# Relational graph layers: a window's row sums issued ahead of the key sums of the next part

### Which function is being tuned?

```python
def _rgcn_conv(x, src, dst, edge_type, edge_weight, W, root, bias):
    xj = x[src]
    m = jnp.zeros((xj.shape[0], W.shape[2]), dtype=x.dtype)
    for r in range(W.shape[0]):                    # 4 relations
        mask = (edge_type == r).astype(x.dtype)[:, None]
        m = m + mask * (xj @ W[r])
    m = m * edge_weight[:, None]
    out = jax.ops.segment_sum(m, dst, num_segments=x.shape[0])
    return out + x @ root + bias
...
h = jax.nn.relu(_rgcn_conv(x, src, dst, edge_type, ew, W1, root1, b1))
h = _rgcn_conv(h, src, dst, edge_type, ew, W2, root2, b2)
```

### What was edited?

In the loop of `summed_parts`, and in the steps behind it, `close_window` of part i-2 is now issued directly behind `pick` of part i, and `key_sums` of part i-1 comes last in the step. Nothing else differs: the same matmuls, waits and signals, in another order on TensorE.

```diff
                 with pe.Fori(0, (LATE - 2) // DEPTH) as c4:
                     for r in range(DEPTH):
                         pick(d, Step(c4, r + 2))
+                        close_window(d, Step(c4, r))
                         key_sums(d, Step(c4, r + 1))
-                        close_window(d, Step(c4, r))
                 for i in range(LATE, PARTS + 2):
                     if i < PARTS:
                         pick(d, Step(0, i))
+                    close_window(d, Step(0, i - 2))
                     if i <= PARTS:
                         key_sums(d, Step(0, i - 1))
-                    close_window(d, Step(0, i - 2))
                     late(i)
```

### What did one profiled run look like?

The page is one execution under the profiler, slowest core; times in us unless marked ns, Lnnn a source line. Parts: engine busy times, 40 slices in busy tenths (PEclk is TensorE's granted clock), DMA queues, the critical chain, the costliest instruction groups (busy, mean ns, idle before and its releaser), DMA issues.

```text
span 2312.2 us, 87464 instructions
## 1 busy us (share of the span) xinstructions
PE 2053.0 (89%) x32260; PEld 1500.0 (65%) x32260; DVE 1936.8 (84%) x5691; ACT 1087.3 (47%) x2584; POOL 602.5 (26%) x629
## 2 busy tenths in 40 slices
PE   7589999999799997698988589999998889999994
PEld 6446666666444445354545238999997369999983
DVE  7699999996889996787877858999997279999986
ACT  0167777774000001000001557777775557777765
POOL 1101111110000000000000215666663046666660
PEclk9769999999899998799999699999999999999996
DMA  3024443336788884577771353334342523333332
GB/s 103 23 98 196 195 182 169 159 170 262 271 285 281 279 280 144 164 249 236 245 250 45 109 181 94 98 99 105 99 103 75 215 81 97 105 100 99 103 94 61
DMA packets 120384, 358.57 MB, mean 155 GB/s; under 512 B 44306, under 2 KB 52220, under 8 KB 118492
## 3 DMA queue, kind: packets, MB, share of 16 engines
q1 hardware_dynamic: 93340, 319.81, 40.8%
q0 software_dynamic: 17008, 35.29, 6.4%
q10 hardware_dynamic: 9936, 2.13, 0.5%
HBM read 247.47 MB, written 109.70 MB: 154 GB/s over the span
## 4 chain that ended last, share of the span: by engine, by line
PE 58%; DVE 26%; issue 11%; DVEq 2%; ACT 2%; POOL 0%; ACTq 0%; DMA 0%; POOLq 0%
PE pa L2115 12%; PE pc L1893 11%; PE pa L1878 10%; DVE kept L1444 9%; PE pb L1905 5%; PE pb L1912 4%; PE pw L1878 3%; PE pw L1983 2%; PE pb L1983 2%; DVE kept L1439 2%; PE pa L2055 2%; PE pw L2101 2%; DVE kept L1530 1%; DVE kept L1519 1%; DVE kept L1539 1%
## 5 line engine op out<-in xcount | busy, mean ns | idle before, releaser
L730 POOL DMA_INDIRECT kept<-rel_table,kept x512 | 502.8, 982 | 462.4 <-DMA kept<-rec_dram 309.0
L2115 PE MATMUL pa<-big,g 128*128 128x448 f16 x2744 | 548.1, 357 | 4.8 <-issue 4.8
L2115 PEld LDWEIGHTS pa<-big,g 128*128 128x128 f16 x2744 | 264.9, 99 | 239.7 <-issue 16.5
L801 ACT ACTIVATE pa<-pa,kept 128x128 f32<-128x128 f32 x1024 | 278.7, 349 | 243.9 <-PE pa L1878 242.2
L1444 DVE TENSOR_SCALAR kept<-iota,kept 128x196 f16<-128x196 f16 x1568 | 317.3, 272 | 0.0
L2055 PE MATMUL pa<-big,g 128*128 128x448 f16 x1372 | 316.1, 353 | 0.8 <-POOL big L753 0.8
L1893 PE MATMUL pc<-dis,hT 128*128 128x224 f16 x2560 | 268.7, 260 | 1.5 <-issue 1.5
L1243 DVE TENSOR_SCALAR dis<-iota,kept 128x224 f16<-128x224 f16 x1280 | 266.4, 290 | 0.0
L1893 PEld LDWEIGHTS pc<-dis,hT 128*128 128x128 f16 x2560 | 235.9, 98 | 15.4 <-issue 1.9
L801 ACT ACTIVATE big<-pw 128x784 f32 (+2 forms) x245 | 190.6, 778 | 84.1 <-PE pw L2072 40.1
L1250 DVE TENSOR_TENSOR hT<-pa,hT 128x512 f16<-128x512 f32 x256 | 174.6, 682 | 61.7 <-ACT hT L801 60.3
(11 more groups left out here) (313 smaller groups left out, 2965.5 us busy)
## 6 DMA issues: line engine op xcount, KB each, us to landing
big<-a_dram SPq DMA_DIRECT2D x196, 784.0 KB, 4.2
a_dram<-big SPq DMA_DIRECT2D x14, 5488.0 KB, 15.2
big<-list_dram SPq DMA_DIRECT2D x128, 320.0 KB
rel_table<-big SPq DMA_DIRECT2D x98, 256.0 KB, 2.0
kept<-rel_table,kept POOLq DMA_INDIRECT x512
kept<-rec_dram SPq DMA_DIRECT2D x128, 30.0 KB
out<-big SPq DMA_DIRECT2D x6, 448.0 KB
rec_dram<-kept ACTq DMA_DIRECT2D x64, 30.0 KB, 2.8
```

What stands on the lines that cost most here:

```text
L730: pool.indirect_dma_start(out=part_rows[:, at.q * OT + t, :], out_offset=None, in_=rel_tables[d], in_offset=bass.IndirectOffsetOnAxis(ap=r ...
L801: return act.activation(out_, in_, func, **kw)
L2115: mm = pe.matmul(pa[:, s, 0:GB], g16[:, half, h, :], a_blocks[:, s, h, :], start=(h == 0 and half == 0), stop=(h == NODE_TILES - 1 and hal ...
```

### What were the times without the change?

| what | value |
|---|---|
| time, median of 3 runs | 2314.41 us (2310.33 to 2315.84) |
| the profiled execution's own time | 2313.91 us |
| its span in the profile | 2312.2 us |
| TensorE matmul busy, share of the span | 2053.0 us, 89% |
| VectorE busy | 1936.8 us, 84% |
| ScalarE busy | 1087.3 us, 47% |
| GpSimd busy | 602.5 us, 26% |

### What was expected?

The prediction took TensorE to bound the part loops. Stalls of 0 to 6 us over 64 pairs of parts, perhaps 1 us a layer for filling and nothing for earlier buffer release were summed to +4 us: 2318 us, range 2307 to 2333.

### What happened to the run time?

Slower: a run takes 0.98% more time than it did.

| | before | after |
|---|---|---|
| time, median | 2313.24 us (2310.33 to 2315.84, 4 runs) | 2335.81 us (2334.36 to 2337.57, 4 runs) |
| span of the profiled execution | 2312.2 us | 2335.3 us |
| mean granted clock of TensorE | 0.952 | 0.953 |
| TensorE matmul busy | 2053.0 us | 2076.3 us |

The ratio is 1.0098 (95% interval 1.0081 to 1.0116): 22.6 us slower. The matmuls are the same 32,260; they are busy for longer.

What follows compares the result with a forecast made beforehand.

Steps and rivals of the forecast that it cites:

- Earlier release of the row buffers is worth nothing: Row buffers in the part loops: freeing them sooner gains 0 us, since TensorE does not wait for the gathers.
- The change removes none of these matmuls and adds none: TensorE's part loop: 12.35 us for two parts cannot shrink by more than the small gaps in it.
- The slack of the one-hot matrices: Row sums behind each short step: slack shrinks from 2.1 to 0.2 us; stall 0 to 0.1 us per pair, 0 to 6 us.
- the strongest way to a slower result: One-hot matrices late in each of 64 pairs by 0.3 us: 19 us, 2333 us; slower overall had chance 0.35.
- The fill of the pipeline: Where the pipeline fills, first gathered rows now hold back key sums too: perhaps 1 us a layer.

### Why was the prediction wrong?

**The measured outcome.** The change made the kernel 22.6 us slower. On TensorE each step runs a pick (160 dense weight loads of 32 columns, by which source rows are picked out of SBUF), the key sums (the sums of the picked rows), the row sums (the sums of the rows that GpSimd's gathers fetched) and, in every second step, the product with the relations' weights; the change put the row sums ahead of the key sums. The main cause is that this moved GpSimd's gathers under TensorE's picks. A gather that was under way there mostly stopped the pick's weight loads once, for about 0.23 us: in 96 steady steps 41 such stalls (9.2 us) became 93 (21.1 us). With TensorE's old order and the gathers alone moved under the picks, the kernel took 2330.62 us, 15.0 more than the kernel before measured beside it (2315.59); with the new order and the gathers alone held back it took 2324.07, 11.7 less than the changed kernel. With plain loads instead of gathers there are no stalls, and the two orders differ by 10.6 us, not 22.6. So about 12 us of the loss come from the gathers, and the other 10.6 separate the two orders even without them.

**"Earlier release of the row buffers is worth nothing, since the gathers are not waited for by TensorE."** This step failed: it put at nothing a term that cost about 12 us. That TensorE does not wait for the gathered rows is right: ahead of the row sums the steady loop of the kernel before shows no wait. But the row sums' signal starts the load of a coming part's record (its indices and weights), and that load starts the part's gathers 2.6 us later. In the steps with the relations' product the first gather began 2.90 us after a pick's start, behind the pick; now it begins 0.95 us after it, under the pick. The collision is on no semaphore, so no wait in the profile of before pointed at it; its trace of the picks did, with the same stall under some of them.

The plain loads, which moved as many bytes without GpSimd and ran under picks too, left no stall, so it is not traffic of this size alone: it takes the gathers as GpSimd issues them. The Trainium skill, "DMA: Bandwidth & Descriptors", section "SWDGE vs HWDGE vs iDMA", says that GpSimd computes a gather's descriptors in software and writes them to rings in SBUF, which loads issued by the sync engine do not use. In these runs the first kind stopped TensorE's weight loads (93 stalls in the changed order) and the second did not (none in the same order). Whether it is the writing of descriptors, the queue or the transfers of the gathers was not tried: a gather's first packets move 0.40 us after its start (median in the kernel before), about when the stalls set in.

**"The change removes none of these matmuls and adds none."** True, and the prediction took from it that the floor of the loop stays. It rose: without any wait or stall a step takes 5.34 instead of 5.26 us, and 6.87 instead of 6.80 with the relations' product. In the short steps before, the 224-column key sums were followed at once by the row sums' loads, and the pick came 0.11 us behind those; now the pick comes 0.19 us behind the key sums. The Trainium skill, "TensorEngine Tiling (Array Packing)", section "Key Properties", says that a change of the tiling mode drains TensorE. Both orders change into the pick's 32-column tiles and out again once a step, so a price that hangs on what runs ahead of the change would fit the 0.11 and 0.19 us; that these gaps are that drain was not tested. If every step pays it, it makes 128 x 0.075 = 9.6 us at most. In the 48 middle pairs of steps without gathers only 3.8 us showed, because less was waited for the low halves that VectorE makes ahead of a pick's second bank (3.7 us against 8.2). The other 6 to 7 us of the 10.6 lie near the starts and ends of the layers: between the two traces the first six parts of the layers differ by 3.6 us and the stretch behind the middle pairs by 5.1, while the stages ahead of the layers, which the order does not touch, were 2.0 us shorter. How much of this belongs to the order stays open.

**The slack of the one-hot matrices.** VectorE's one-hot matrices, which the row sums need, were forecast to be ready 0.2 us ahead of them, with 0 to 6 us of stalls and, as the strongest way to a slower result, a wait of 0.3 us in every pair of parts and 2333 us. The time came near that by luck, for the mechanism did not occur: the matrices ended at 1578.86 for row sums at 1579.23, and the row sums followed the pick without a wait for them.

**The fill of the pipeline** was put at 1 us a layer. From a layer's first pick to its seventh the two layers took 40.9 and 40.1 us, and 41.3 and 41.9 after the change: about the size forecast. The terms of the forecast, 0 to 6 us and 1 us for each of two layers, have their middle at 5 us and not at the 4 us that it gave as their sum; next to the term that was left out this is small.

### What carries over to other kernels?

A signal that frees a buffer is also a start signal: when an instruction is moved, follow its semaphore through to the engine that it sets off, and ask what runs beside that engine's work at the new time, even where nobody waits for the result. The stretch of dense, very short weight loads on TensorE was the place where GpSimd's gathers cost time here; under longer matmuls they were free: in the order of before, the key sums' 20 loads took 1.84 us in every steady step, with gathers and with plain loads. And the same matmuls in another order are not the same time: read what each boundary costs, key sums to pick or row sums to pick, from the gaps in the weight loads.

### What did the runs show of the hardware?

In these runs a gather on GpSimd stopped TensorE's stream of weight loads of 14 ns each, in the picks. In the five traces with gathers there were 321 stalls in 480 steady picks, and 320 of them ended 0.64 us, within 0.11 us, after the start of a gather; they last 0.20 to 0.23 us in the mean. It matters when: of 271 gathers for which that point, 0.64 us after the start, fell in the first 1.0 us of a pick, none stopped it, and of 396 later ones 320 did. The key sums (92 ns a load) show no such gap, though gathers run beside them too: their loads took 1.84 us in each of 99 steady steps of the kernel before, and in each of 100 with plain loads in the same order. A likely reading is that TensorE's instruction supply is what pauses, and that it runs ahead of the array far enough to hide this at a pick's start and under longer matmuls: in the changed kernel the register operation ahead of a pick's second bank of 64 loads is issued at 1571.65, when the array is at its 52nd load. This was argued from the trace and not shown. Instruction fetch is not it: between 1422 and 1750 us no packet of the instruction queues moved in that trace, and the stalls went on there.
